# A macaron block on eight cores: a new order of the engines up to the fourth scores, and value products shared between query blocks and between heads

## The diff under test

The middle part of the transposed probabilities holds 64 keys of the even head in rows 0 to 63 and 64 keys of the odd head in rows 64 to 127. It is now multiplied in one matmul by `vm`, which holds the values of the even head in its upper rows and columns 0 to 8, the values of the odd head in its lower rows and columns 32 to 40, and zeros elsewhere. For INNER the other key parts are arranged so that both query blocks use the same 128 keys: one matmul with 128 columns per head. Keys are laid out with a turned copy for this, the mask has an order for even and one for odd heads. The padding of `vm` is written by GpSimd and VectorE at the start, and its values by ScalarE. The scores signal each head by itself. The order of TensorE, VectorE and ScalarE between the second normalisation and scores(3) is new: scores(0) stands ahead of the hidden transposes of HALO, and the centring of w3 is split.

```diff
@@ -34,14 +34,15 @@
 LOWER, UPPER = slice(0, EH // 2), slice(EH // 2, EH)
 NCH = EH // P
 VD = HD + 1
+FOLD = 32 + VD
 BLOCK = 64
 KEYS = BLOCK + 2 * HALO_WIDTH
 
 
 
 
-EVEN, ODD, MIDDLE = 0, (2, 6), (4, 8)
-CHUNKS = 10
+SHARED, EVEN, ODD, CHUNKS = 0, 2, 4, 6
+
 
 ROWS = 32
 GROUP = ROWS // HD
...
@@ -267,14 +268,20 @@
     j.q = sb("q", [C, P])
     j.qm = sb("qm", [C, OWN_TILES, GROUP, P])
 
-    j.k = sb("k", [C, OWN_TILES, 2, 3, BLOCK])
+    j.k_in = sb("k_in", [C, 2, 4, BLOCK])
+    j.k = sb("k", [C, 2, 3, BLOCK])
+
     j.v = sb("v", [P, CHUNKS, H // 2, VD])
+
+    j.vm = sb("vm", [P, 2 * OWN_TILES, H // 2, FOLD])
 
     j.s_q_ps = sem("q_ps")
     j.s_k_ps = sem("k_ps")
...
@@ -434,6 +441,9 @@
     pool.wait_ge(m.ident_set, 1)
     nc.gpsimd.tensor_scalar(m.centring[:], m.ident, -1.0 / C, None, ALU.add).then_inc(m.centring_set, 1)
     nc.gpsimd.memset(j.v[:], 1.0).then_inc(j.s_ones, 1)
+    pool.wait_ge(j.s_ones, 1)
+    nc.gpsimd.memset(j.vm[BLOCK:, :, :, 0:32], 0.0).then_inc(j.s_ones, 1)
+    pool.wait_ge(j.s_ones, 2)
 
     pool.wait_ge(m.mhalf_set, 1)
     pool.wait_ge(n1.s_ve, OWN_TILES)
@@ -449,8 +459,9 @@
     scaled_twice(f1, HALO)
     rstd(n2, OUTER)
 
-    pool.wait_ge(j.s_k, 3)
-    nc.gpsimd.tensor_copy(j.k[:, OUTER, :, 0:2, :], j.k[:, INNER, :, 0:2, :]).then_inc(j.s_k_shared, 1)
+    pool.wait_ge(j.s_k, 2)
+    nc.gpsimd.tensor_copy(j.k[:, 0, 0:2, :], j.k_in[:, 0, 0:2, :]).then_inc(j.s_k_shared, 1)
+    nc.gpsimd.tensor_copy(j.k[:, 1, 0:2, :], j.k_in[:, 1, 0:3:2, :]).then_inc(j.s_k_shared, 1)
 
     pool.wait_ge(j.s_q, 1)
     nc.gpsimd.tensor_tensor(j.qm[:, OUTER], j.q[:].unsqueeze(1).broadcast_to([C, GROUP, P]),
...
@@ -613,6 +627,9 @@
         variance(n2, t)
 
     nc.vector.memset(m.small[:, 2 * E:], 0.0).then_inc(m.pad_set, 1)
+    nc.vector.memset(j.vm[0:BLOCK, :, :, HD:VD], 1.0).then_inc(j.s_padding, 1)
+    nc.vector.memset(j.vm[BLOCK:, :, :, 32 + HD:FOLD], 1.0).then_inc(j.s_padding, 1)
+    nc.vector.memset(j.vm[0:BLOCK, :, :, VD:FOLD], 0.0).then_inc(j.s_padding, 1)
     dve.wait_ge(m.in_x, 16)
     stats(n1, m.x0, INNER)
     stats(n1, m.x0, OUTER)
@@ -670,12 +687,13 @@
 
 
     def extremes(quad):
-        dve.wait_ge(a.s_score, quad + 1)
         for i in range(QUAD):
             head = QUAD * quad + i
+            dve.wait_ge(a.s_score, head + 1)
             pair, at = head // 2, slice(i % 2 * KEYS, (i % 2 + 1) * KEYS)
+            first = ((1 - i % 2) * BLOCK, 4 * BLOCK)[head // H]
             nc.vector.tensor_tensor_reduce(
-                out=a.sc[:, pair, at], in0=a.score[i][:, 0:KEYS], in1=m.bands[:, head // H, :],
+                out=a.sc[:, pair, at], in0=a.score[i][:, 0:KEYS], in1=m.bands[:, first:first + KEYS],
                 scale=-HD ** -0.5, scalar=CEILING, op0=ALU.add, op1=ALU.min,
                 accum_out=a.mx[:, head:head + 1]).then_inc(a.s_max, 1)
 
@@ -755,7 +773,12 @@
         nc.vector.scalar_tensor_tensor(f.hT[:, t, 2 * i:2 * i + 2, :].rearrange("p n q -> p (n q)"), f.th[:, t, half],
                                        1.0, f.ww[:, t, half], ALU.add, ALU.mult).then_inc(f.s_h[t], 1)
 
-    hidden_from(f1, HALO)
+    dve.wait_ge(f1.s_g, TILES)
+    dve.wait_ge(f1.s_b, TILES)
+    hidden_half(f1, HALO, LOWER)
+    dve.wait_ge(j.s_k, 2)
+    nc.vector.tensor_copy(j.k_in[:, :, 3, :], j.k_in[:, ::-1, 0, :]).then_inc(j.s_k_turned, 1)
+    hidden_half(f1, HALO, UPPER)
     dve.wait_ge(m.in_bands, 16)
     for quad in range(QUADS):
         extremes(quad)
...
@@ -852,24 +877,41 @@
     tanh(f1, HALO)
     transposed(n2, j.xnT[:, INNER, :], INNER)
     act.wait_ge(m.in_wa, 16)
-    keys(INNER, INNER, 0, slice(None))
-    keys(INNER, INNER, 2, slice(None, None, -1))
+    keys(INNER, j.k_in[:, :, 1:3, :].rearrange("c s n k -> c s (n k)"),
+         j.k_ps[INNER].unsqueeze(1).broadcast_to([C, 2, P]))
     weights_centred(m.gatec[:], m.gatec_ps, 1)
+    transposed(n2, j.xnT[:, OUTER, :], OUTER)
     weights_centred(m.w1c[:], m.w1c_ps, 2)
-    transposed(n2, j.xnT[:, OUTER, :], OUTER)
-    keys(OUTER, INNER, 1, slice(None))
-    weights_centred(m.w3c[:], m.w3c_ps, 3)
+    keys(OUTER, j.k_in[:, :, 0, :], blocks(OUTER))
     act.wait_ge(j.s_q_ps, OUTER + 1)
     nc.scalar.activation(j.q[:], j.q_ps[OUTER], ACT.Identity, bias=m.bq).then_inc(j.s_q, 1)
-
-
-    def values(chunks, rows, n, first):
-        act.wait_ge(j.s_ones, 1)
+    weights_centred(m.w3c[:], m.w3c_ps, 3)
+
+
+    def values(chunks, n, first):
+        act.wait_ge(j.s_ones, 2)
         act.wait_ge(j.s_v_ps, n + 1)
         c = chunks.stop - chunks.start
-        ps = j.v_ps[n][rows, first * BLOCK:(first + c) * BLOCK]
-        nc.scalar.activation(j.v[rows, chunks, :, 0:HD], ps.rearrange("p (n h d) -> p n h d", n=c, h=H // 2), ACT.Copy
-                             ).then_inc(j.s_v, 1)
+        nc.scalar.activation(j.v[:, chunks, :, 0:HD],
+                             j.v_ps[n][:, first * BLOCK:(first + c) * BLOCK].rearrange("p (n h d) -> p n h d", n=c, h=H // 2),
+                             ACT.Copy).then_inc(j.s_v, 1)
+
+
+    def lower_values(n, t, first):
+        act.wait_ge(j.s_padding, 3)
+        act.wait_ge(j.s_v_ps, n + 1)
+        nc.scalar.activation(j.vm[0:BLOCK, 2 * t:2 * t + 2, :, 0:HD],
+                             j.v_ps[n][0:BLOCK, first * BLOCK:(first + 2) * BLOCK].rearrange("p (n h d) -> p n h d", n=2,
+                                                                                           h=H // 2),
+                             ACT.Copy).then_inc(j.s_v, 1)
+
+
+    def upper_values(first):
+        act.wait_ge(j.s_v_ps, 1)
+        nc.scalar.activation(j.vm[BLOCK:, :, :, 32:32 + HD].rearrange("p (t n) h d -> p t (n h) d", t=OWN_TILES),
+                             j.v_ps[0][BLOCK:, first * BLOCK:(first + 2) * BLOCK].rearrange("p (r d) -> p r d", d=HD)
+                             .unsqueeze(1).broadcast_to([BLOCK, OWN_TILES, H, HD]),
+                             ACT.Copy).then_inc(j.s_v, 1)
 
 
     def exponential(pair):
@@ -914,16 +956,18 @@
         if quad == 7:
             heads_transposed(0)
         exponential(2 * quad)
-        if quad == 0:
-            values(slice(EVEN, ODD[OUTER]), slice(0, P), 0, 0)
-        else:
+        if quad >= 1:
             pair_transposed(2 * quad - 1)
         if quad == 3:
-            keys(HALO, OUTER, 2, slice(None))
+            keys(HALO, j.k[:, :, 2, :], blocks(HALO))
         if quad == 4:
-            values(slice(ODD[OUTER], MIDDLE[OUTER]), slice(0, P), 1, 0)
-            values(slice(MIDDLE[OUTER], CHUNKS), slice(0, BLOCK), 1, 2)
+            values(slice(ODD, CHUNKS), 1, 0)
+            lower_values(1, OUTER, 2)
         exponential(2 * quad + 1)
+        if quad == 0:
+            values(slice(SHARED, ODD), 0, 0)
+            lower_values(0, INNER, 4)
+            upper_values(4)
         if quad == 2:
             transposed(n2, j.xnT[:, HALO, :], HALO)
     turned(f2, 0)
...
@@ -1031,13 +1075,18 @@
                                     j.xnT[:, tile, half * BLOCK:(half + 1) * BLOCK], wv, start=True, stop=True)
         return last
 
+    def project_shared_values(place):
+        wv = m.wv.rearrange("c (h e d) -> c e h d", e=2, d=HD)[:, place]
+        nc.tensor.matmul(j.v_ps[0][:, place * BLOCK:(place + 1) * BLOCK], j.xnT[:, INNER, :], wv, start=True, stop=True)
+
     def project_own_values():
-        pe.wait_ge(j.s_k, 3)
+        pe.wait_ge(j.s_k, 2)
+        project_shared_values(0)
+        project_shared_values(1)
         for b in range(2):
-            project_values(0, EVEN + b, 0, (0, (INNER, b)), (1, (OUTER, b)))
-            project_values(0, ODD[INNER] + b, 1, (0, (OUTER, b)), (1, (INNER, 1 - b)))
-            project_values(0, MIDDLE[INNER] + b, 0, (0, (INNER, 1 - b)))
-            last = project_values(0, MIDDLE[INNER] + b, 1, (1, (INNER, b)))
+            project_values(0, 2 + b, 0, (0, (OUTER, b)), (1, (INNER, b)))
+            project_values(0, 4 + b, 0, (0, (OUTER, b)))
+            last = project_values(0, 4 + b, 1, (1, (OUTER, b)))
         last.then_inc(j.s_v_ps, 1)
 
     def project_halo_keys():
...
@@ -1062,9 +1111,15 @@
             rows = slice(i * ROWS, (i + 1) * ROWS)
             for b in range(2):
                 block = slice(b * BLOCK, (b + 1) * BLOCK)
+                if t == OUTER:
+                    seen = j.k[rows, b]
+                elif i % 2:
+                    seen = j.k_in[rows, b, 0:3]
+                else:
+                    seen = j.k_in[rows, 1 - b, 1:4]
                 last = nc.tensor.matmul(a.score[i][block, 0:KEYS], j.qm[rows, t, member, block],
-                                        j.k[rows, t, b].rearrange("c n k -> c (n k)"), start=True, stop=True)
-        last.then_inc(a.s_score, 1)
+                                        seen.rearrange("c n k -> c (n k)"), start=True, stop=True)
+            last.then_inc(a.s_score, 1)
 
 
     def pair_transposes(pair):
...
@@ -1072,9 +1127,9 @@
         if pair >= 2:
             pe.wait_ge(a.s_pT[pair % 2], pair // 2)
```

(102 more changed lines are left out.)

## The program it belongs to

```python
def reference(x, in_proj_w, in_proj_b, out_w, out_b, gate_w, w1, w2, w3):   # x (1, 2048, 128)
    x = x + 0.5 * ffn(layernorm(x))     # 8 experts of width 64, the 2 best of each row, silu gates
    x = x + attn(layernorm(x))          # 16 heads of 8, a row sees keys at a distance of at most 64
    x = x + 0.5 * ffn(layernorm(x))
    return x

def attn(x):
    q, k, v = split(x @ in_proj_w.T + in_proj_b)
    scores = q @ k.T / sqrt(8)          # per head, -inf where |i - j| > 64
    return (softmax(scores) @ v) @ out_w.T + out_b
```

## Baseline

| | |
|---|---|
| time, median of 3 runs | 58.98 us (58.92 to 59.12) |
| the profiled execution: its own time, its span | 59.31 us, 57.6 us |
| TensorE (PE) matmul busy | 50.7 us, 88% |
| VectorE (DVE) busy | 41.5 us, 72% |
| ScalarE (ACT) busy | 31.0 us, 54% |
| GpSimd (POOL) busy | 16.6 us, 29% |
| chain that ended last, by engine | PE 47%, DVE 23%, DMA 11%, issue 8%, POOL 3% |

### One profiled run, no edit

How to read it: one execution, slowest core, us unless ns; L and a number is a source line. 1 busy time by engine, 2 the same in 40 slices (tenths; PEclk the granted TensorE clock), 3 DMA queues, 4 the chain that set the end, 5 groups by cost and what they waited for, 6 DMA issues and landing times.

```text
span 57.6 us, 1727 instructions; the slowest of 8 cores (56.6 to 57.6 us)
## 1 busy us (share of the span) xinstructions
PE 50.7 (88%) x639; PEld 33.5 (58%) x639; DVE 41.5 (72%) x182; ACT 31.0 (54%) x90; POOL 16.6 (29%) x33
## 2 busy tenths in 40 slices
PE   4999769998899969999899999899999997994940
PEld 1335324536668835886457676477667795952820
DVE  1073774899996591878997867997968867799920
ACT  0074050734154659796799693998973361745000
POOL 5805030876038406300630000000003206459000
DMA  0684982000000000000000000000000000000011
GB/s 0 151 89 100 284 275 88 2 0 0 6 0 0 0 0 0 11 6 0 0 11 0 0 0 11 0 0 0 11 0 0 11 0 6 0 0 0 0 46 46
DMA packets 1880, 1.66 MB, mean 29 GB/s; under 512 B 336, under 2 KB 1616, under 8 KB 1872
## 3 DMA queue, kind: packets, MB, share of 16 engines
q1 hardware_dynamic: 1152, 0.95, 7.3%
q10 hardware_dynamic: 720, 0.60, 3.6%
HBM read 1.42 MB, written 0.13 MB: 27 GB/s over the span
## 4 chain that ended last, share of the span: by engine, by line
PE 47%; DVE 23%; DMA 11%; issue 8%; POOL 3%; ACT 2%; SPq 1%; DVEq 0%; POOLq 0%
DMA w<-in_w 11%; PE psum L1079 9%; PE psum L1065 7%; PE psum L1103 4%; PE psum L1110 4%; PE psum L981 3%; PE psum L1201 3%; PE psum L975 3%; PE psum L1030 3%; PE psum L1127 3%; DVE f_g L575 2%; DVE f_hT L755 2%; DVE a_sc L677 2%; DVE f_u L742 2%; DVE f_h L582 2%
## 5 line engine op out<-in xcount | busy, mean ns | idle before, releaser
L879 ACT ACTIVATE a_pr<-a_sc,a_mx 128x192 f32<-128x192 f32 x32 | 12.7, 446 | 2.3 <-DVE a_mx L677 2.2
L677 DVE CUSTOM_DVE_ANT_0 a_sc<-psum,bands 128x192 f32<-128x192 f32 x32 | 9.5, 353 | 2.5 <-PE psum L1065 2.3
L408 POOL TENSOR_TENSOR n_rstd<-n_ve,mhalf 128x1 f32<-128x1 f32 x6 | 3.3, 544 | 23.8 <-DVE n_ve L502 23.7
L987 PE MATMUL psum<-const-bfloat16-1.0 128*128 128x512 bf16 x19 | 6.9, 500 | 0.8 <-PEq L1307 0.8
L1079 PE MATMUL psum<-ident,a_pr 128*128 128x128 f32 x48 | 7.2, 280 | 0.4 <-ACT a_pr L879 0.3
L1079 PEld LDWEIGHTS psum<-ident,a_pr 128*128 128x128 f32 x48 | 5.2, 141 | 2.0 <-ACT a_pr L879 1.5
L1065 PE MATMUL psum<-k,qm 32*64 32x192 f32 x128 | 5.3, 347 | 0.0
L684 DVE COPY a_pT<-psum 128x384 f32<-128x384 f32 x8 | 4.4, 552 | 0.7 <-PE psum L1079 0.7
L417 POOL TENSOR_TENSOR f_uu<-f_u,f_sc 128x512 f32<-128x512 f32 x3 | 3.8, 1272 | 2.6 <-DVE f_u L565 2.1
L884 ACT ACTIVATE a_pT<-psum 128x384 f32<-128x384 f32 x8 | 3.8, 481 | 0.7 <-PE psum L1079 0.7
L987 PEld LDWEIGHTS psum<-const-bfloat16-1.0 128*128 128x128 bf16 x19 | 2.3, 123 | 3.3 <-issue 2.8
(11 more groups left out here) (108 smaller groups left out, 99.7 us busy)
## 6 DMA issues: line engine op xcount, KB each, us to landing
w<-in_w ACTq DMA_DIRECT2D x1, 259.5 KB, 7.2
w<-in_w ACTq DMA_DIRECT2D x2, 128.0 KB, 4.1
w<-in_w SPq DMA_DIRECT2D x2, 128.0 KB, 6.7
w<-in_w SPq DMA_DIRECT2D x1, 256.0 KB, 7.5
x<-in_x SPq DMA_DIRECT2D x1, 128.0 KB, 2.5
out<-x SPq DMA_DIRECT2D x2, 64.0 KB, 1.5
bands<-in_bands SPq DMA_DIRECT2D x1, 96.0 KB, 7.4
x<-in_x SPq DMA_DIRECT2D x1, 64.0 KB, 2.4
```

Of the source, the lines that this page charges most:

```text
L677: nc.vector.tensor_tensor_reduce(out=a.sc[:, pair, at], in0=a.score[i][:, 0:KEYS], in1=m.bands[:, head // H, :], scale=-HD ** -0.5, scalar ...
L879: nc.scalar.activation(a.pr[:, pair, e * KEYS:(e + 1) * KEYS], a.sc[:, pair, e * KEYS:(e + 1) * KEYS], ACT.Exp, bias=a.mx[:, head:head + 1 ...
L987: nc.tensor.matmul(m.idle_ps[bank][:, 0:columns], nc.const_aps.tensor(1.0, [P, P], BF16), nc.const_aps.tensor(1.0, [P, columns], BF16), st ...
```

## Forecast, written ahead of the run

TensorE was taken as the bound (busy 11.68 of 12.10 us, then 4.74 of 4.90). Value products 1.5 us and order 0.5 us made 2.0, counted as 1.2 after ScalarE's and VectorE's added copies: 58.98 - 1.2 = 57.8 us, between 56.9 and 58.7.

## Measured

New time over old: 1.0132, so slower.

| | before | after |
|---|---|---|
| time, median of 4 runs each | 58.95 us (58.92 to 59.12) | 59.92 us (59.60 to 60.52) |
| the profiled execution: its own time, its span | 59.31 us, 57.6 us | 60.52 us, 58.4 us |
| TensorE matmul busy, instructions | 50.7 us, 639 | 50.6 us, 539 |
| VectorE, ScalarE, GpSimd busy | 41.5, 31.0, 16.6 us | 42.7, 31.4, 17.4 us |
| time outside the span (own time less the slowest core's span) | 1.72 us (22 runs on one chip: 1.67 to 1.83) | 2.11 us (4 runs: 2.02 to 2.12); 2.09 in ten runs of each of the first two experiments |

The changed kernel is slower: ratio 1.0132, 95% interval 1.0076 to 1.0189, or about 0.8 us. The profiled execution of after, where core 1 began its products with w1 only at 8.76 us, counts as a slow one and is left out of that ratio; the median of the other three is 59.62 us.

What follows compares the result with a forecast made beforehand.

Steps and rivals of the forecast that it cites:

- Value products: TensorE's value products: INNER quad 0.44 instead of 0.68 us, OUTER 0.56; 1.5 us less over four quads of each.
- All on the chain of waits: TensorE's value products: the whole 1.5 us taken off lies on the chain of waits.
- The order: Start of attention: scores(0) 0.3 us earlier, VectorE another 0.3 us sooner by head signals; 0.5 us counted from scores(2) on.
- Given back to ScalarE: ScalarE, 85% busy: three value copies instead of one of 0.47 us, about 0.5 us more; limits part of the quads.
- The forecast's way to a slower kernel: ScalarE's copies delay exponentials 0.5 us or more, VectorE's copy the first mask, products become waits: 59.3 us; slower 0.08.

Runs made afterwards that it cites:

- the first two experiments: Changed kernel with pair 3's transposes ahead of scores(3): ratio 1.0032, 59.17 us; changed kernel with the middle product cut to 9 columns: ratio 1.0040.

## Looking back

### Why the prediction was wrong

The forecast was 57.8 us, 1.2 us faster; measured were 59.92 us, with a ratio of 1.0132 (1.0076 to 1.0189).

**Main cause of the outcome.** The part that was to pay 1.5 us, cheaper value products, paid nothing: a quad took 0.69 us against 0.68, because TensorE pauses when the next operands have another shape, and each quad still has two groups of products with a pause behind each. Two costs were left. The transposes of pair 3 stand behind scores(3), which turns the early lead into a loss: 0.29 us of body (first matmul with w1 to the end, 49.60 against 49.31 us on the median core), and with these transposes moved ahead of scores(3), the rest as changed, the body is 49.02 us. And 0.39 us lie outside the span (2.11 against 1.72 us), of which the padding's memsets bring 0.25 us. 0.29 + 0.39 = 0.68 us of the 0.8 us of the ratio. The rest is within its interval and within the chance of late weights on some core.

**Value products: the step that failed first.** The forecast priced eight padded instructions of 64 columns, two side by side, at 0.22 us and eight of 128 columns, four side by side, at 0.22 us, and so 0.44 us for an INNER quad instead of 0.68 and 0.56 us for an OUTER one. The changed kernel takes 0.35 + 0.34 = 0.69 us for either: the 1.5 us saved were none. The overlap was as forecast. Padded products start in pairs, 56 ns from one pair to the next (28 ns each, forecast 55 / 2 = 27), and products of 9 columns in fours, 56 ns apart with 64 columns and 113 ns with 128. So the streaming of each group is the 0.22 us of the forecast, and the two groups of the kernel before stream in 0.22 us each too.

The term that was left out is the pause between two groups whose operands in the array have different shapes. From the last start of a padded group (128x41) to the first start of the next (128x9) it is 148 to 150 ns in all 64 changes on the eight cores, and before 149 to 150 ns from 128x9 to 64x9. Beyond its streaming a group takes 0.12 to 0.13 us more (for the padded one 0.03 us of that is its first round, 0.09 us long). The forecast took the old price as measured, pauses included (0.34 us for 16 instructions, 21 ns each, of which 14 ns are streaming), and computed the new one without them. With them it is 2 x (0.22 + 0.12) = 0.68 us before as after: two groups, two pauses. Three readings speak for the shape as the cause. With the same operand cut to 9 columns, thus shaped like those of the next group, the pause is gone, the next group starts before this one has ended, and the quad takes 0.55 us at the same pace of pairs. In the changed kernel a 128x41 product and a 128x64 one follow each other after 51 to 53 ns. And in the kernel before the pause comes between 9-column operands that differ in rows alone. A kernel with another order of the shapes was not run.

The page "TensorEngine Tiling (Array Packing)" of the Trainium skill, section "Available Configurations", lists for a full-depth product four column tiles of 32 or two of 64; an operand of 41 columns then shares the array with one other. The trace agrees: two side by side, 28 ns each.

**"All on the chain of waits": also wrong.** With the padded product cut to 9 columns, TensorE had 1.1 us less to do and the body was 0.45 us shorter. TensorE 97% busy over 12 us does not make each of its instructions worth its length: ahead of a point where it waits for ScalarE, saved time is waited away.

**The order: right in direction, not followed to its end.** Forecast was scores(0) 0.3 us sooner and 0.5 us for scores(2) and on. Counted from the first matmul with w1, scores(0) came 0.47 us sooner (13.56 against 14.03 us), VectorE's first mask 0.58 us (0.6 forecast), scores(2) 0.75 us and scores(3) 0.86 us. Then scores(4) came 0.38 us later than before. The forecast did not follow the new sequence past scores(2). ScalarE copies one of each two transposed pairs, in order, between its exponentials. With pair 3 transposed after scores(3) it idled 0.56 us, the exponentials of pair 5 slid, and TensorE waited for them: 3.86 us from scores(3) to scores(4) instead of 2.62. With only the transposes of pair 3 moved ahead of scores(3) it was 2.84 us.

**Given back to ScalarE: wrong mechanism.** Forecast was about 0.5 us more copying of values as the brake. The three copies took 1.0 us instead of 0.47, but with them all in place and pair 3 moved the body was 0.29 us shorter than the kernel before. It was the place of one group of transposes, for which ScalarE's sequence waits, and not the amount of ScalarE's work. The forecast's way to a slower kernel, 59.3 us by these added copies, is not what happened either.

**Not in the sum at all: time outside the span.** The forecast has no term for the memsets that write the padding. Inside the span they cost nothing: with them added to the kernel before, the body stayed at 49.33 us. But the time outside the span rose by 0.25 us. GpSimd's memset alone (0.96 us in the timeline, with two waits) raised it by 0.23 us; VectorE's three (1.76 and 1.83 us in two runs), a larger mask (1.75) and two more semaphores (1.71) by nothing that these runs tell from none. By which mechanism an instruction inside the span lengthens the time outside it was not found. Some 0.14 us more of the changed kernel is open: the 24 added waits of VectorE are not it (1.70 and 1.75 us with them alone). The second copy of keys on GpSimd, VectorE's turned copy and the new sequences were not tried.

**What worked.** In the kernel before, signalling the scores head by head shortened the body by 0.26 us with nothing else changed, since VectorE starts its masks before the quad is done and waits 0.9 us less for scores. The changed kernel with pair 3 moved is 0.29 us shorter than the kernel before; it has these signals too, but how much of its gain is theirs was not run.

### What to carry to other kernels

Price small matmuls in two terms, both from the trace: the rounds that the busiest place of the array goes through, and the pause at each change to operands of another shape. Never set a measured price that holds the pauses against a computed one that does not. Merging instructions, or padding an operand so that fewer do the work, can leave both terms as they were. When a sequence is reordered, follow each engine that alternates between producing and copying through the whole stretch: a group moved behind its consumer's turn costs more than the lead it makes. And compare own time less span as well as span, since setup work on GpSimd that is hidden in the timeline can still appear in the time.

### What the runs showed of the hardware

- At the full granted clock (1.00 in these stretches) float32 instructions of 64 columns at one place of the array start 56 ns apart, with operands of 9 and of 41 columns alike; four places (128x9) or two (128x41) work side by side at that pace, and with 128 columns it is 113 ns.
- Between groups whose operands differ in shape (128x41 to 128x9, 128x9 to 64x9) the next start comes 148 to 150 ns after the last one. Between groups of one shape (128x9) there is no such pause, and instructions at free places start ahead of earlier ones: the next group at 39.15 us, the last of the group before at 39.20 us. From 128x41 to 128x64 it is 51 to 53 ns.
- The time outside the span was 1.67 to 1.83 us in 51 runs of the kernel before on three chips (medians 1.72, 1.73 and 1.72), and it answers to instructions inside the kernel: 1.95 us in two runs with one more GpSimd memset of 64x1024 and its two waits.
- The body repeats within 0.15 us from core to core (49.27 to 49.41 us before), while the first matmul with w1 ranges from 7.3 to 8.2 us before and from 7.1 to 8.8 us after in the profiled executions. In each of them the slowest core is, to 0.1 us, the one that began with w1 last.
